# A state-space scan's sums into y: one accumulating transfer per state against two, one per half of the tokens

### What does this kernel compute?

```python
def step(h, inp):
    dA_t, dBx_t, C_t = inp
    h = dA_t * h + dBx_t                       # (b, 256, 16 states)
    y_t = jnp.einsum('bdn,bn->bd', h, C_t)     # the sum over the states
    return (h, y_t)
...
y = jnp.moveaxis(ys, 0, 1) + xs * D
y = y * jax.nn.silu(z)
out = jnp.einsum('bse,de->bsd', y, out_w)
...
x = x + attn_a(layernorm(x)); x = x + ffn(layernorm(x)); x = x + attn_b(layernorm(x)); x = x + ffn(layernorm(x))
```

### What does the change do?

The transfer of each state is split by tokens into two of 512 KB. Each has a semaphore of its own, is started after its half of `times_c`, and adds columns 0 to 511 or 512 to 1023 of both channel groups. Each half of `times_b` and of `gate_y` waits for the transfers of its own half.

```diff
-        hc_added = sem("hc_added")
+        hc_added = [sem(f"hc_added{i}") for i in range(TH)]
...
-                pool.wait_ge(bc_free, 1 + BC_USES * b + 2 * TH * (n + 1))
-                if not isinstance(b, int) or NS * b + n > 0:
-                    pool.wait_ge(hc_added, 16 * (NS * b + n))
-                pool.sem_inc(sum_begun, 1)
-                nc.gpsimd.dma_start(ypost[q][:, :, :], hs[n % 2][:, :, :], accum_op=ALU.add).then_inc(hc_added, 16)
-
-            def gate_y(i, q):
-
-                pool.wait_ge(hc_added, rows(i, 1) * NS * 16 + NS * 16)
                 for th in range(TH):
                     cols = slice(th * BANK, (th + 1) * BANK)
+                    pool.wait_ge(bc_free, 1 + BC_USES * b + 2 * TH * n + TH + th + 1)
+                    if not isinstance(b, int) or NS * b + n > 0:
+                        pool.wait_ge(hc_added[th], 16 * (NS * b + n))
+                    pool.sem_inc(sum_begun, 1)
+                    nc.gpsimd.dma_start(ypost[q][:, :, cols], hs[n % 2][:, :, cols],
+                                        accum_op=ALU.add).then_inc(hc_added[th], 16)
+
+            def gate_y(i, q):
+
+                for th in range(TH):
+                    cols = slice(th * BANK, (th + 1) * BANK)
+                    pool.wait_ge(hc_added[th], rows(i, 1) * NS * 16 + NS * 16)
                     nc.gpsimd.tensor_tensor(ypost[q][:, :, cols], ypost[q][:, :, cols], zs[q][:, :, cols],
                                             ALU.mult).then_inc(gated, 1)
...
-                if not isinstance(j, int) or j >= 2:
-                    dve.wait_ge(hc_added, (j - 1) * 16)
                 for th in range(TH):
                     cols = slice(th * BANK, (th + 1) * BANK)
+                    if not isinstance(j, int) or j >= 2:
+                        dve.wait_ge(hc_added[th], (j - 1) * 16)
                     u = 2 * TH * n + th
                     dve.wait_ge(bc_full, BC_USES * b + u + 1)
```

### Where does the old version spend its time?

The page is one execution under the profiler, slowest core; times in us unless marked ns, Lnnn a source line. Parts: engine busy times, 40 slices in busy tenths (PEclk is TensorE's granted clock), DMA queues, the critical chain, the costliest instruction groups (busy, mean ns, idle before and its releaser), DMA issues. The chain is left out here.

```text
span 2169.5 us, 22245 instructions
## 1 busy us (share of the span) xinstructions
PE 1716.5 (79%) x7218; PEld 1022.5 (47%) x7218; DVE 1810.1 (83%) x2391; ACT 1148.7 (53%) x1741; POOL 682.2 (31%) x445
## 2 busy tenths in 40 slices
PE   5465378847978987689876988679877888899988
PEld 2121134522535544455453655355444555576666
DVE  2799999999989899898899989998998999834341
ACT  2533336633645555555654546455555554566655
POOL 0001302720344323433334323443234433233233
PEclk9585568957978998889987999889998998999999
DMA  2254354444333432343342433234323443400000
GB/s 80 49 116 97 79 106 85 100 87 92 66 66 79 86 69 59 69 88 73 73 88 45 94 77 64 63 68 88 69 59 73 90 82 74 89 12 11 1 11 10
DMA packets 46820, 151.01 MB, mean 70 GB/s; under 512 B 3133, under 2 KB 29808, under 8 KB 30320
## 3 DMA queue, kind: packets, MB, share of 16 engines
q0 software_dynamic: 18432, 134.23, 30.7%
q1 hardware_dynamic: 28272, 15.34, 2.5%
HBM read 11.14 MB, written 4.19 MB: 7 GB/s over the span
## 5 line engine op out<-in xcount | busy, mean ns | idle before, releaser
L826 DVE TENSOR_TENSOR_SCAN hs<-dA,hs 128x1024 f32<-128x1024 f32 x256 | 650.3, 2581 | 5.8
L1170 PE MATMUL ffn_bank<-fnT,w1s 128*128 128x512 f32 x1024 | 543.0, 657 | 73.3 <-ACT hid L581 69.2
L1182 PE MATMUL ffn_bank<-w2s,hid 128*128 128x128 f32 x4096 | 545.4, 291 | 0.0
L1182 PEld LDWEIGHTS ffn_bank<-w2s,hid 128*128 128x128 f32 x4096 | 507.4, 203 | 56.3 <-issue 56.3
L446 POOL TENSOR_TENSOR xr<-xr,wout_tmp 128x512 f32<-128x512 f32 x240 | 361.8, 1507 | 498.8 <-DVE wout_tmp L903 284.4
L1134 PE MATMUL bc_bank<-bcs,sel 64*128 64x512 f32 x512 | 283.9, 563 | 283.8 <-DVE hs L837 245.8
L581 ACT ACTIVATE hid<-ffn_bank 128x512 f32<-128x512 f32 x512 | 299.4, 597 | 224.8 <-PE ffn_bank L1170 222.9
L418 POOL DMA_DIRECT2D ypost<-hs x128 | 112.0, 875 | 874.7 <-DVE hs L837 850.8
L1134 PEld LDWEIGHTS bc_bank<-bcs,sel 64*128 64x128 f32 x512 | 105.6, 210 | 543.2 <-DVE hs L837 292.9
L1170 PEld LDWEIGHTS ffn_bank<-fnT,w1s 128*128 128x128 f32 x1024 | 185.5, 201 | 288.6 <-issue 184.1
L816 DVE TENSOR_TENSOR hs<-du,bc_bank 128x1024 f32<-128x1024 f32 x256 | 300.7, 1214 | 12.0 <-PE bc_bank L1134 8.8
(11 more groups left out here) (150 smaller groups left out, 1391.8 us busy)
## 6 DMA issues: line engine op xcount, KB each, us to landing
ypost<-hs POOLq DMA_DIRECT2D x128, 1024.0 KB, 7.0
xt<-in_x SPq DMA_DIRECT2D x8, 512.0 KB, 4.1
xh<-in_x SPq DMA_DIRECT2D x8, 512.0 KB, 4.9
out<-xr SPq DMA_DIRECT2D x8, 512.0 KB, 3.2
w1s<-in_w SPq DMA_DIRECT2D x1, 1024.0 KB, 6.1
dA<-in_in_w SPq DMA_DIRECT2D x1, 256.0 KB
dA<-in_out_w SPq DMA_DIRECT2D x1, 128.0 KB
dA<-in_Wqkv SPq DMA_DIRECT2D x1, 64.0 KB
```

The costliest lines, as they stand in the source:

```text
L826: last = nc.vector.tensor_tensor_scan(h[:, dh, :], dA[(n + q) % 3][:, dh, :], h[:, dh, :], 0.0, ALU.mult, ALU.add)
L1170: nc.tensor.matmul(ffn_bank[u % 3][:, :], w1s[:, e, fc * P:(fc + 1) * P], fnT[f][:, th * BANK:(th + 1) * BANK], start=True, stop=True).the ...
L1182: last = nc.tensor.matmul(ffn_bank[u % 3][:, tb * C:(tb + 1) * C], hid[:, v, fc, tb * P:(tb + 1) * P], w2s[:, e, fc, :], start=(fc == 0), ...
```

### What were the times without the change?

| what | us |
|---|---|
| median of 3 runs | 2172.33 |
| the profiled execution: time, span in the profile | 2171.26, 2169.5 |
| VectorE busy | 1810.1 (83%) |
| TensorE matmul busy | 1716.5 (79%) |
| ScalarE busy | 1148.7 (53%) |
| GpSimd busy | 682.2 (31%) |
| GpSimd idle ahead of `gate_y`, ended by the DMA into `ypost` | 32.1, in 8 times |
| VectorE idle ahead of `times_b` (L816) | 12.0, of it 8.8 for the PSUM bank of B |
| from 1180 to 1400 us: VectorE, TensorE busy in 220 us | 199.91, 187.31 |
| from 1895 us to the end: VectorE, TensorE busy in 274 us | 89.98, 255.97 |

### What was predicted before the run?

VectorE was taken to set the pace up to 1895 us, TensorE behind it. Transfer waits and extra issues counted 0 us each, shifts 1 us in all, none sure: predicted 2171 us, range 2162 to 2185.

### Faster or slower?

Change in run time: +1.0%.

The changed kernel takes 2196.14 us (median of 4 runs, 2194.68 to 2198.13) against 2173.47 us (2172.07 to 2176.18) for the kernel before on the same chip: a ratio of 1.0103, 95% interval 1.0086 to 1.0121. It is about 23 us slower. The time lies above the range.

The account below looks back on a forecast made before the run.

Parts of the forecast that it names:

- the change touches neither VectorE's nor TensorE's own work: Whole kernel: both engines' work stays the same; the change acts only through when a transfer lands and through GpSimd.
- GpSimd's extra issues: 128 more transfers at 0.87 us each, falling into the 1.17 us of `times_c`'s second half when GpSimd waited: 0 us.
- The freed wait ahead of the gating: GpSimd's wait before gating y: up to 2.6 us per batch freed, earlier batches hidden behind VectorE's queue; 1 us for shifts.
- hidden from VectorE: Between `times_c` and `times_b`: transfer lands with 1.6 us left, halves perhaps in about 4.4 us; extra wait free, 0 us.
- The other side that was named: Transfers in 2 KB pieces at twice their share: 10.4 us engine time, not 5.2; about 2195 us; slower by over 0.2%: 0.25.
- the room for the second half: In the slower case, the second half lands 12.2 us after the first issue against 11.2 us available; about 1 us lost.
- The tail: Last batch: the projection isn't waiting for the freed wait; the chain runs through 5.36 us of expert matmuls up to it.

### Why was the prediction wrong?

The main cause of the 23 us (2173.5 to 2196.1 us): GpSimd spends longer, and later, in the issues of the transfers, and VectorE, which sets the pace while the scans run, waits for GpSimd inside its own instructions. VectorE is busy 17.8 us longer with the same instructions (1827.9 against 1810.1 us), which is most of the 26.9 us between the two profiled executions. An issue is the GpSimd instruction that starts a transfer. The six kernels that keep GpSimd's adds of the experts' outputs whole show the link: the later a state's last issue ends, the longer VectorE's instructions beside these adds. Stretched time is what an instruction takes above the 20th percentile of its group, and the gating is GpSimd's multiplication of the finished sum y by `zs`. All in us:

| kernel | last issue ends after the product with C, median | stretched beside the adds | beside the gating | VectorE busy | time |
|---|---|---|---|---|---|
| before, with a further short issue in the early place | 1.47 | 97.7 | 16.9 | 1806.9 | 2175.66 |
| before | 1.53 | 106.5 | 16.9 | 1810.1 | 2173.22 |
| before, its one transfer in 256 pieces | 1.86 | 109.4 | 10.5 | 1808.5 | 2171.51 |
| the change, gating as before | 1.95 | 114.7 | 17.0 | 1823.2 | 2190.53 |
| the change | 1.95 | 114.5 | 21.3 | 1827.9 | 2196.14 |
| two transfers after the whole product | 2.42 | 125.9 | 16.5 | 1835.0 | 2200.22 |

The time itself does not rise from row to row: the first three lie within 4.2 us of each other, though their adds' column spans 12.

Point by point:

- The prediction held that the change touches neither VectorE's nor TensorE's own work. This is the step that failed. It took an instruction's duration as a property of the instruction. A 128 x 8 sum that needs 0.17 us took 0.57 us before and 1.24 us after at one place, ending each time 0.04 us after GpSimd's add. The signs stood in the trace of before: scans with a median of 2291 ns and a maximum of 6511 ns.
- GpSimd's extra issues were to fall into time in which it waited, and to cost 0. This step failed with it. A second issue in the early place was free when it was short: with 128 pieces of 32 bytes added there, the kernel took 2175.66 us, 1.0008 (0.9998 to 1.0018) of before. The change's early issue has 256 pieces, lasts 1.2 us instead of the 0.87 that the prediction took, and holds VectorE until about 0.3 us beyond the product. The late one ends 1.95 us after the product at the median, instead of 1.53.
- The freed wait ahead of the gating was counted as a gain of up to 2.6 us per batch, most of it hidden. It was freed (GpSimd's wait for the transfers there fell from 32.1 to 5.1 us), and it cost: in the first batch the halves met the scans apart, and one pair of scans took 8.09 us instead of 4.47. With the gating alone put back the kernel took 2190.53 us, 5.6 us less.
- The transfers were said to be hidden from VectorE, as halves would land in about 4.4 us. They were hidden: the trace shows no wait for a landing ahead of the product with B, and with one transfer of 256 pieces, landing after 7.9 us instead of 7.0, the kernel took 2171.51 us. But a half landed in 6.4 us, not 4.4.
- The other side that was named, 2 KB pieces at twice the cost, gave 2195 us, near the time measured, by a mechanism that did not act. The DMA engines' time per state rose by 0.96 us (5.20 to 6.16), not by 5.2 us, and pieces of 4 KB in two late transfers were slower still (2200.22 us). Of its sum, the room for the second half was 10.9 us and not 11.2, as the first issue begins 0.5 us before the product ends.
- The tail was said to follow the scans unchanged. Nearly so: the chain after the last scan is the same, with the projection straight behind 5.36 us of expert matmuls, and 1.8 us longer in all.

Of the 23 us, 5.6 are the gating's. Of the 17 that are left, about half goes through GpSimd's expert adds: with the adds cut to an eighth the two transfers cost 8.7 us instead of 17.3, give or take 3 us by the spread of the runs, and in the traces with full adds the stretched time beside them is 8.2 us more (114.7 against 106.5). In the other half, the traces with the adds cut show 4.9 us more of VectorE instructions stretched over issues. The last few us are not assigned. What also stays open is why one issue of 256 pieces, which ends 0.33 us later, cost nothing in all, while the change's late issue, 0.42 us later, is part of 17 us. Its trace has 2.9 us more beside the adds and 6.4 us less beside the gating, which is luck. The likeliest difference is the early issue of 256 pieces, but no run had that one alone.

### What carries over to other kernels?

Before work is moved to an engine that "was waiting", look at which instructions of the bottleneck engine stand over it, and compare their minimum, median and maximum: a tiny instruction with a maximum of four times its minimum waits for somebody, though no list of waits names it. An issue of an accumulating transfer from GpSimd is work on GpSimd, priced here by its pieces and not by its bytes. Splitting along the inner dimension made two issues of one and gave each twice the pieces: GpSimd's time in them went from 112.0 to 315.7 us. Starting GpSimd work earlier can be a loss if it then begins ahead of a long VectorE instruction instead of behind it, as the first batch's gating did.

### What did the runs show of the hardware?

- An issue that stood alone took 0.87 us at the median with 128 pieces, whether they had 32, 4096 or 8192 bytes, and 1.20 us with 256 pieces of 2048 or 4032 bytes. A second one 0.6 us behind the first took 1.19 us with 128 pieces of 4096 bytes, and one 1.1 us behind took 1.33 us with 256 of 2048, but 0.86 us with 128 of 8192 behind 128 of 32.
- GpSimd's next instruction starts 0.61 us after an issue of 128 pieces began and 0.75 us after one of 256, before the issue's own end in the trace.
- VectorE's instructions with two operands in SBUF, even of 8 elements per partition, wait to the end of a running GpSimd add (0.57 and 1.24 us instead of 0.17), and beside the gating even one with a single operand did (`mmu`, 2.26 us). The norm's statistics, with one operand in SBUF, did not wait (0.30 us at most, 0.28 at the median), and the products with an operand in PSUM never did (1.20 to 1.23 us). Cutting those adds from 128 to 16 channels took the kernel from 2174.93 to 2095.24 us (ratio 0.9633, 0.9617 to 0.9649).
- Accumulating 1 MB from SBUF into SBUF took 5.2 us of each DMA engine in pieces of 8 KB, and 6.2 us in pieces of 2 KB: a fourth of the piece cost 18% more time.
